# Decayed and state products in two halves with one buffer, thirteen result buffers, and the mask copy behind the normalisations, in a one-core attention and expert layer

## The chip, the core and the metric

The kernel runs on one core of a Trainium2 chip. The metric is the device time in microseconds; the times of before are three runs of one program. TensorE (PE) multiplies, with its weight loads (PEld) beside the products; VectorE (DVE), ScalarE (ACT) and GpSimd (POOL) work element by element; SyncE (SP) issues transfers. Each engine takes its instructions in the order in which the program lists them, and waits on semaphores.

## The reference, cut to what matters

One layer over 4 x 512 tokens of width 256: attention with 16 query heads on 4 key heads of 128, made of a causal softmax part and a gated linear part (a recurrence over tokens), then a residual and a normalisation, then a router that sends each token to 2 of 8 experts, a residual and a normalisation.

```python
qs = jax.nn.softmax(q.astype(jnp.float32), axis=-1)
ks = jax.nn.softmax(k.astype(jnp.float32), axis=-1)
gl = jax.nn.log_sigmoid(g.astype(jnp.float32)) / GATE_NORM
def step(S, inp):
    q_t, k_t, v_t, g_t = inp
    S = S * jnp.exp(g_t)[..., None] + k_t[..., None] * v_t[..., None, :]
    o_t = jnp.einsum('bhk,bhkv->bhv', q_t, S)
    return (S, o_t)
...
y = jnp.einsum('bhqk,bkhd->bqhd', attn, sv)
o = 0.5 * y + 0.5 * o_gla
```

## The kernel before

The attention part goes through 16 groups g (4 batches by 4 key heads), each with 4 query heads side by side. A group has four stages c = 0 to 3, one for each 128 tokens: 64 units u = 4g + c. Groups 8 to 15 carry router work beside the attention. There is no scheduler: the order on each engine is written out by hand, in a function `step(g, c)` for each engine, and semaphores tie the engines together. Stage c works ahead: it projects unit c + 2, prepares the gates and transposes of unit c + 1, and finishes unit c.

The linear part is worked out in chunks. `qd` holds queries and keys with their decay factors. TensorE transposes it into PSUM (`PR` for the queries, `MS` for the keys); ScalarE copies the queries to `qdT` (`qd_out`), VectorE the keys to `kdT` (`k_out`). There are two `qdT` buffers, taken in turn. Two products read them:

- the decayed product L593, `gla_matrix`: `kdT` by `qdT` into `OA`, once for each unit (64). VectorE then multiplies it by the causal mask into `am` (`mask_gla`, L1084).
- the state product L624, in `gather`: the state `U` by `qdT` into `OA`, for c > 0 (48), followed by the gathered products L631 of the values with the weights. ScalarE copies `OA` to `oT_hi` (`o_out`), VectorE makes the low half `oT_lo` (`o_low`), and only then may the next unit's L593 write `OA`.

Both are products of f32 tensors. The scores (L585), the projections (L518) and the output (L604) are already made from high and low halves: the high half is a copy of the value in type `F32R`, the low half the difference, and three products high by high, high by low and low by high are summed. On the state's way, VectorE writes `Ut` from `MS` (`update_state`), and ScalarE scales it to `U` and `Us` (`carry_state`).

In ScalarE's step the order is: `oT_hi`, `U` and `Us`, the exponentials of the scores (L841), of the gates, the copy of the projection, of the weights (`wT`), of the rotated queries (`rq_hi`), of `qdT`, the feature exponentials (L879, five) and the gate logarithms. In VectorE's: `oT_lo`, `Ut`, score maxima, for c > 0 the masked copy, the gate clamp `gc`, the weights' scaling `pr` in two pairs, output sum, maxima `nmx`, `wT`, the key copies, `rq_lo`, gates.

The experts come last: 39 pages of 128 tokens, whose results ScalarE copies to `yo` and GpSimd sends to memory. `yo` has five buffers in turn:

```python
def y_out(q):
    act.wait_ge(s_dn, q + 1)
    later(act, s_y[q % YO], 16 * (q // YO))
    nc.scalar.copy(yo[:, q % YO, :], OA[:, 0:HID]).then_inc(s_yo, 1)
```

Of the kernel before, what the change touches and what calls it, by code (L numbers as in the profile page):

```python
# [37 lines left out]
P128 = 128  # L38
# [31 lines left out]
YO = 5  # L70
# [18 lines left out]
def layer_kernel(nc, x_rows, x_cols, wqkv, wo_in, wgu, wdn, gate, rope_cos, rope_sin, cmat, cmask, slot_x, plane, out):  # L89
    with ExitStack() as ctx:  # L90
# [56 lines left out]
        qdT = sb("qdT", [P128, 2, GQ * P128], F32)  # L147
        kdT = sb("kdT", [P128, P128], F32)
# [7 lines left out]
        Ut = sb("Ut", [P128, D], F32)  # L156
# [5 lines left out]
        eabs = sb("eabs", [P128, D], F32)  # L162
# [57 lines left out]
        yo = eqkf[:, 0:YO * HID].rearrange("p (a n) -> p a n", a=YO)  # L220
        xTB = qdT[:, :, :].rearrange("p a b -> p (a b)")
# [45 lines left out]
        s_sc, s_nm, s_exp, s_rl, s_pn = (sem(n) for n in ("s_sc", "s_nm", "s_exp", "s_rl", "s_pn"))  # L267
        s_at, s_am, s_pt, s_wta, s_wtd = (sem(n) for n in ("s_at", "s_am", "s_pt", "s_wta", "s_wtd"))
# [231 lines left out]
        def _(pe):  # L500
            def project(g, c, between=None, at=3):

                u = C * g + c
                cc = c % C
                kv = kv_of(g, c)
                pe.wait_ge(s_xls, x_tile(g, c) + 1)

                later(pe, s_cp, u)
                later(pe, s_rqT, u - 1)
                if c > 2:  # L510
                    pe.wait_ge(s_rql, 3 * g + c - 2)
# [77 lines left out]
            def gla_matrix(g, c):  # L589
                u = C * g + c  # L590
                later(pe, s_oTl, u)
                pe.wait_ge(s_qdT, u + 1)
                pe.matmul(OA[:, :], kdT[:, :], qdT[:, c % 2, :], start=True, stop=True).then_inc(s_at, 1)  # L593
# [22 lines left out]
            def gather(g, c, has_next, k=None):  # L616

                u = C * g + c
                pe.wait_ge(s_am, u + 1)
                if k in TURN_AT:  # L620
                    pe.wait_ge(s_xe, TURN_AT[k] + 1)
                if c:
                    pe.wait_ge(s_U, 3 * g + c)
                    pe.matmul(OA[:, :], U[:, :], qdT[:, c % 2, :], start=True, stop=False)  # L624
                pe.wait_ge(s_v, u + 1)
                for j in range(c + 1):
                    if j < c:
# [192 lines left out]
        def _(act):  # L820
# [23 lines left out]
            def carry_state(g, c):  # L844
# [64 lines left out]
            def qd_out(g, c):  # L909
# [3 lines left out]
                later(act, s_o, u - 1)  # L913
                nc.scalar.copy(qdT[:, c % 2, :], PR[:, 512:1024]).then_inc(s_qdT, 1)
# [59 lines left out]
            def y_out(q):  # L974
                act.wait_ge(s_dn, q + 1)
                later(act, s_y[q % YO], 16 * (q // YO))
                nc.scalar.copy(yo[:, q % YO, :], OA[:, 0:HID]).then_inc(s_yo, 1)  # L977
# [84 lines left out]
        def _(dve):  # L1062
# [105 lines left out]
            def k_out(g, c):  # L1168
# [217 lines left out]
            def step(g, c, first=False, last=False, k=None):  # L1386
# [13 lines left out]
                if c:  # L1400
                    mask_gla(g, c)
# [7 lines left out]
                if c == 0:  # L1409
                    mask_gla(g, c)  # L1410
# [135 lines left out]
            k_out(0, 0)  # L1546
            feature_sums(0, 1)
# [66 lines left out]
        def _(pool):  # L1614
# [108 lines left out]
            def send_back(q):  # L1723
# [4 lines left out]
                                             yo[:, q % YO, :], None, bounds_check=2 * B * N - 1, oob_is_err=False).then_inc(s_y[q % YO], 16)  # L1728
# [93 lines left out]
```

## Time and profile before

| | |
|---|---|
| median of 3 runs | 942.73 us (941.15 to 943.13) |
| the profiled execution | 952.46 us, span 950.7 us |
| TensorE busy | 907.8 us, 95% of the span |
| VectorE busy | 675.1 us, 71% |
| ScalarE busy | 662.2 us, 70% |
| GpSimd busy | 635.6 us, 67% |
| mean granted clock of TensorE | 0.985 |

Busy time is the union of an engine's instructions; issuing and waiting don't count. The granted clock is the share of TensorE's full clock, 2.4 GHz; 0.5 is its other level, 1.2 GHz. The profiled execution took longer than the three timed runs, so sums from the trace are made against its own time.

### The profile page before, as it was taken

What the parts mean: (1) busy time and instruction counts of PE and PEld (TensorE: products, weight loads), DVE (VectorE), ACT (ScalarE), POOL (GpSimd) and SP (SyncE); (2) the same over time, 40 slices, a digit from 0 to 9 for tenths busy, and PEclk for the clock granted to TensorE, in tenths of its full rate; (3) what the DMA queues carried; (4) which work ended last, traced back from release to release, by engine and by line L of the source; (5) the groups of instructions that cost most, each with busy time, mean ns of one, the idle gap of its engine ahead of it and who ended that gap; (6) DMA issues with size and microseconds to landing.
All of it is one profiled execution on the core that took longest, in us unless ns stands there. A gap on an engine that the chain in (4) does not pass through costs nothing.

```text
span 950.7 us, 18329 instructions
## 1 busy us (share of the span) xinstructions
PE 907.8 (95%) x5145; PEld 714.4 (75%) x5145; DVE 675.1 (71%) x2010; ACT 662.2 (70%) x2147; POOL 635.6 (67%) x603
## 2 busy tenths in 40 slices
PE   7899999999999999999999999999999998888996
PEld 4677777777777777777777787787777766677895
DVE  4786877676767676767676969786887867573457
ACT  6677777777777777777676868677776766344656
POOL 6868686767565657777686757777676888444341
PEclk9899999999999999999999999999999999798999
DMA  7101100000000000700000001001002111133346
GB/s 261 34 12 29 29 24 1 6 13 7 1 0 0 0 0 7 212 24 1 1 2 1 1 1 43 1 2 32 1 17 104 61 39 57 52 111 101 108 139 210
DMA packets 30970, 41.48 MB, mean 44 GB/s; under 512 B 3230, under 2 KB 25631, under 8 KB 30624
## 3 DMA queue, kind: packets, MB, share of 16 engines
q1 hardware_dynamic: 27472, 31.98, 11.1%
q0 software_dynamic: 3408, 8.43, 2.5%
q8 instruction: 40, 0.66, 0.3%
q14 instruction: 50, 0.41, 0.1%
HBM read 24.72 MB, written 16.59 MB: 43 GB/s over the span
## 4 chain that ended last, share of the span: by engine, by line
PE 74%; DVE 11%; ACT 4%; issue 4%; POOL 3%; DMA 2%; another core or an unknown queue 1%; POOLq 0%; SPq 0%; DVEq 0%; ACTq 0%
PE PR L518 11%; PE OA L631 11%; PE S L585 9%; PE MS L604 8%; PE S L613 7%; PE OA L593 4%; PE S L731 4%; PE OA L624 3%; PE OA L748 3%; PE PR L558 3%; PE PR L564 3%; ACT eqk L879 2%; DVE S L1077 2%; POOL slot_x L1720 1%; DMA acc<-in_x_rows 1%
## 5 line engine op out<-in xcount | busy, mean ns | idle before, releaser
L1647 POOL TENSOR_TENSOR qd<-eqk,eg 128x512 f32<-128x512 f32 x63 | 74.9, 1189 | 142.6 <-issue 137.2
L631 PE MATMUL OA<-wT,V 128*128 128x512 f32 x320 | 149.8, 599 | 0.0
L841 ACT ACTIVATE S<-S,nm 128x128 f32<-128x128 f32 (+3 forms) x256 | 126.7, 495 | 9.6 <-DVE nm L1077 8.9
L1077 DVE CUSTOM_DVE_ANT_0 S<-S,maskb 128x128 f32<-128x128 f32 (+3 forms) x256 | 118.3, 518 | 16.1 <-PE S L585 12.3
L879 ACT ACTIVATE eqk<-qkv,nmx 128x128 f32<-128x128 f32 x320 | 124.3, 396 | 4.0 <-DVE nmx L1152 3.9
L1635 POOL TENSOR_TENSOR eqk<-eqk,rse 128x640 f32<-128x640 f32 x63 | 79.6, 1263 | 57.7 <-DVE rse L1195 37.0
L631 PEld LDWEIGHTS OA<-wT,V 128*128 128x128 f32 x320 | 60.2, 192 | 70.0 <-issue 70.0
L1111 DVE TENSOR_TENSOR pr<-S,rl 128x256 f32<-128x256 f32 (+3 forms) x128 | 105.6, 825 | 4.5
L1624 POOL TENSOR_TENSOR rp<-qkv,cos 128x640 f32<-128x640 f32 x64 | 99.6, 1557 | 6.7 <-ACT qkv L869 6.7
L1627 POOL TENSOR_TENSOR rp<-rp,rt 128x640 f32<-128x640 f32 x64 | 99.8, 1559 | 5.0
L604 PE MATMUL MS<-wo,oT_hi 128*128 128x256 f32 (+1 forms) x512 | 97.6, 289 | 4.1 <-DVE gc L1120 1.9
L1624 POOL TENSOR_TENSOR rt<-qkv,sin 128x640 f32<-128x640 f32 x64 | 99.5, 1555 | 0.0
L613 PE MATMUL S<-cm,pr 128*128 128x128 f32 x640 | 84.1, 280 | 7.5 <-DVE pr L1111 7.2
L900 ACT COPY wT<-S 128x512 f32<-128x512 f32 x96 | 51.9, 594 | 55.1 <-PE S L613 52.8
L604 PEld LDWEIGHTS MS<-wo,oT_hi 128*128 128x128 f32 x512 | 78.8, 190 | 10.2 <-DVE gc L1120 5.6
L613 PEld LDWEIGHTS S<-cm,pr 128*128 128x128 f32 x640 | 72.6, 143 | 12.1 <-DVE pr L1111 8.6
L518 PE MATMUL PR<-w_hi,ring_hi 128*128 128x512 f32 (+1 forms) x252 | 75.0, 379 | 1.0 <-ACT qkv L869 1.0
L1727 POOL DMA_INDIRECT plane<-eqk,back x39 | 38.1, 978 | 54.2 <-ACT eqk L977 44.3
L604 PE MATMUL MS<-wo,oT_lo 128*128 128x256 f32 (+1 forms) x256 | 72.2, 282 | 0.0
L585 PE MATMUL S<-KT_hi,rq_hi 128*128 128x256 f32 (+2 forms) x192 | 69.3, 361 | 2.7 <-DVE rq_lo L1187 2.4
L518 PE MATMUL PR<-w_hi,ring_lo 128*128 128x512 f32 (+1 forms) x252 | 71.3, 364 | 0.0
L593 PE MATMUL OA<-qdT,kdT 128*128 128x512 f32 x128 | 65.8, 595 | 2.2 <-DVE oT_lo L1069 2.2
(251 smaller groups left out, 2460.6 us busy)
## 6 DMA issues: line engine op xcount, KB each, us to landing
qkv<-slot_x SPq DMA_DIRECT2D x39, 129.0 KB
slot_x<-zero SPq DMA_DIRECT2D x3, 1290.0 KB, 14.5
stage<-in_wgu SPq DMA_DIRECT2D x8, 352.0 KB, 3.2
stage<-in_wqkv SPq DMA_DIRECT2D x6, 384.0 KB, 3.6
xraw<-in_x_cols SPq DMA_DIRECT2D x16, 128.0 KB, 2.4
acc<-in_x_rows SPq DMA_DIRECT2D x1, 2048.0 KB, 11.6
dn_w<-in_wdn SPq DMA_DIRECT2D x1, 2048.0 KB, 8.0
pr<-plane SPq DMA_DIRECT2D x8, 256.0 KB, 2.9
```

The lines of the kernel that those rows point to most:

```text
L518: last = pe.matmul(PR[:, a:b], x[:, cc, k, :], wq_cols(w, kv, k, a, b), start=(i == 0), stop=(i == len(steps) - 1))
L585: last = pe.matmul(S[:, h, 0:n], q[:, h * 128:(h + 1) * 128], k[:, 0:n], start=(i == 0), stop=(i == len(steps) - 1))
L593: pe.matmul(OA[:, :], kdT[:, :], qdT[:, c % 2, :], start=True, stop=True).then_inc(s_at, 1)
L604: last = pe.matmul(MS[:, 0:HID], o[:, h * 128:(h + 1) * 128], r, start=(i == 0), stop=(i == len(steps) - 1))
L613: last = pe.transpose(S[:, j, h * 128:(h + 1) * 128], pr[:, h, j * 128:(j + 1) * 128], ident)
L631: last = pe.matmul(OA[:, :], V[:, j, :], wT[:, j, :], start=(c == 0 and j == 0), stop=(j == c))
L841: nc.scalar.activation(S[:, h, 0:n], S[:, h, 0:n], ACT.Exp, bias=nm[:, h:h + 1], scale=-1.0, accum_out=ls[:, h:h + 1]).then_inc(s_exp, 1)
L879: last = nc.scalar.activation(eqk[:, par, h * 128:(h + 1) * 128], qkv[:, c % C, h * 128:(h + 1) * 128], ACT.Exp, bias=nmx[:, h:h + 1], sca ...
L1077: nc.vector.tensor_tensor_reduce(out=S[:, h, 0:n], in0=S[:, h, 0:n], in1=maskb[:, N - n:N], scale=-1.0, scalar=FAR, op0=ALU.add, op1=ALU.m ...
L1111: nc.vector.tensor_tensor(pr[:, h, 0:n], S[:, h, 0:n], rl[:, h].rearrange("p (h o) -> p h o", o=1) .to_broadcast([P128, 2, n]), ALU.mult). ...
L1624: nc.gpsimd.tensor_tensor(to.rearrange("p (h w d) -> p h w d", w=2, d=64), src, tab, ALU.mult).then_inc(s_rt, 1)
L1627: nc.gpsimd.tensor_tensor(rp[:, c % 2, :], rp[:, c % 2, :], rt[:, :], ALU.add).then_inc(s_rp, 1)
```

## The change

The decayed product and the state product are made from halves. ScalarE's copy of the queries becomes the high half `qd_hi` (type `F32R`), VectorE makes the low half `qd_lo` from `PR`; the keys get `kd_hi` and `kd_lo`; the state `U` gets `U_hi` (ScalarE) and `U_lo` (VectorE). The two halves take the space of the two `qdT` buffers, so there is one `qdT` instead of two, and `qd_out` waits for the product that read the unit before it. `Ut` and `U` become one tensor, as do `eabs` and `nabs`. `xTB`, a name for `qdT`'s space in the expert part, gets space of its own. The results of the expert pages get thirteen buffers, in the space of tensors that are no longer used. The masked copy goes behind both normalisations in every stage.

```diff
-YO = 5
+YO = 13
...
-        qdT = sb("qdT", [P128, 2, GQ * P128], F32)
-        kdT = sb("kdT", [P128, P128], F32)
+        with nc.sbuf_tensor("qdT", [P128, 2, GQ * P128], F32R) as qdT:
+            pass
+        xTB = sb("xTB", [P128, 2 * GQ * P128], F32)
+        kd_hi = sb("kd_hi", [P128, P128], F32R)
+        kd_lo = sb("kd_lo", [P128, P128], F32R)
...
-        Ut = sb("Ut", [P128, D], F32)
+        U_hi = sb("U_hi", [P128, D], F32R)
+        U_lo = sb("U_lo", [P128, D], F32R)
+        Ut = U
...
+                later(pe, s_qdl, u - 1)
...
-                pe.matmul(OA[:, :], kdT[:, :], qdT[:, c % 2, :], start=True, stop=True).then_inc(s_at, 1)
+                pe.wait_ge(s_kT, 3 * u + 3)
+                pe.matmul(OA[:, :], kd_hi[:, :], qd_hi, start=True, stop=False)
+                pe.matmul(OA[:, :], kd_lo[:, :], qd_hi, start=False, stop=False)
+                pe.wait_ge(s_qdl, u + 1)
+                pe.matmul(OA[:, :], kd_hi[:, :], qd_lo, start=False, stop=True).then_inc(s_at, 1)
...
-                    pe.wait_ge(s_U, 3 * g + c)
-                    pe.matmul(OA[:, :], U[:, :], qdT[:, c % 2, :], start=True, stop=False)
+                    pe.wait_ge(s_Uh, 3 * g + c)
+                    pe.matmul(OA[:, :], U_hi[:, :], qd_hi, start=True, stop=False)
+                    pe.matmul(OA[:, :], U_hi[:, :], qd_lo, start=False, stop=False)
+                    pe.wait_ge(s_Ul, 3 * g + c)
+                    pe.matmul(OA[:, :], U_lo[:, :], qd_hi, start=False, stop=False).then_inc(s_uq, 1)
...
+                act.wait_ge(s_U, 3 * g + c)
+                nc.scalar.copy(U_hi[:, :], U[:, :]).then_inc(s_Uh, 1)
...
-                later(act, s_o, u - 1)
-                nc.scalar.copy(qdT[:, c % 2, :], PR[:, 512:1024]).then_inc(s_qdT, 1)
+                if c == 1:
+                    act.wait_ge(s_at, u)
+                elif c:
+                    act.wait_ge(s_uq, 3 * g + c - 1)
+                nc.scalar.copy(qd_hi, PR[:, 512:1024]).then_inc(s_qdT, 1)
...
-                nc.vector.tensor_copy(kdT[:, :], MS[:, 128:256]).then_inc(s_kT, 1)
+                nc.vector.tensor_copy(kd_hi[:, :], MS[:, 128:256]).then_inc(s_kT, 1)
...
+                nc.vector.tensor_tensor(kd_lo[:, :], MS[:, 128:256], kd_hi[:, :].bitcast(F32), ALU.subtract).then_inc(s_kT, 1)
+
+            def qd_low(g, c):
+
+                u = C * g + c
+                dve.wait_ge(s_qdT, u + 1)
+                nc.vector.tensor_tensor(qd_lo, PR[:, 512:1024], qd_hi.bitcast(F32), ALU.subtract).then_inc(s_qdl, 1)
+
+            def state_low(g, c):
+
+                dve.wait_ge(s_Uh, 3 * g + c)
+                nc.vector.tensor_tensor(U_lo[:, :], U[:, :], U_hi[:, :].bitcast(F32), ALU.subtract).then_inc(s_Ul, 1)
...
-                if c:
-                    mask_gla(g, c)
...
                 normalise(g, c, 1)
-                if c == 0:
-                    mask_gla(g, c)
+                if c:
+                    state_low(g, c)
+                mask_gla(g, c)
...
                     k_out(g, c + 1)
                     q_low(g, c + 1)
+                    if c:
+                        qd_low(g, c + 1)
                 if c == 0:
                     prepare(g, c + 2)
+                    qd_low(g, c + 1)
                     o_low(g, c)
                     gate_out(g, c + 2)
```

Two places show what the engines do now. The first is on VectorE, in stage 0 to 1 of the second group, from the output sum to `oT_lo`. Before:

```order
L1143 SCALAR_TENSOR_TENSOR acc<-MS,acc 128x256 [waits s_op]
L1160 TENSOR_TENSOR wT<-S,am 128x512 [waits s_o,s_am,s_pt]
L1177 CAST KT_hi<-MS 128x128 [waits s_at,s_sc,s_trk]
L1178 COPY kdT<-MS 128x128
L1180 TENSOR_TENSOR KT_lo<-MS,KT_hi 128x128 [waits s_kT]
L1187 TENSOR_TENSOR rq_lo<-PR,rq_hi 128x512 [waits s_rqT]
L1152 TENSOR_REDUCE nmx<-qkv 128x5 [waits s_eq,s_cp]
L1069 TENSOR_TENSOR oT_lo<-OA,oT_hi 128x512 [waits s_oT]
```

The same place now:

```order
L1163 SCALAR_TENSOR_TENSOR acc<-MS,acc 128x256 [waits s_op]
L1180 TENSOR_TENSOR wT<-S,am 128x512 [waits s_o,s_am,s_pt]
L1197 CAST KT_hi<-MS 128x128 [waits s_at,s_sc,s_trk]
L1198 CAST kd_hi<-MS 128x128
L1200 TENSOR_TENSOR KT_lo<-MS,KT_hi 128x128 [waits s_kT]
L1202 TENSOR_TENSOR kd_lo<-MS,kd_hi 128x128 [waits s_kT]
L1220 TENSOR_TENSOR rq_lo<-PR,rq_hi 128x512 [waits s_rqT]
L1172 TENSOR_REDUCE nmx<-qkv 128x5 [waits s_eq,s_cp]
L1208 TENSOR_TENSOR qdT<-PR,qdT 128x512 [waits s_qdT]
L1089 TENSOR_TENSOR oT_lo<-OA,oT_hi 128x512 [waits s_oT]
```

The low half of the keys and that of the decayed queries (L1208) stand between the key copies and `oT_lo`.

The second is on ScalarE, from the state copies of stage 1 of the second group to the feature exponentials. Before:

```order
L850 ACTIVATE U<-Ut,eg 128x128 [waits s_o,s_eg,s_kvr]
L853 ACTIVATE Us<-U,eg 128x128 [waits s_U]
L833 CAST wo<-stage 128x512 [waits s_job1]
L841 ACTIVATE S,ls<-S,nm 128x256 [waits s_nm] x4
L861 ACTIVATE eg<-gc 128x130 [waits s_gc]
L862 ACTIVATE eg<-gc 128x128
L869 COPY qkv<-PR 128x768 [waits s_v,s_proj]
L900 COPY wT<-S 128x512 [waits s_pt,s_o]
L907 CAST rq_hi<-PR 128x512 [waits s_sc,s_trq]
L914 COPY qdT<-PR 128x512 [waits s_o,s_trd]
L879 ACTIVATE eqk,se<-qkv,nmx 128x128 [waits s_re,s_qd,s_mx]
```

The same place now:

```order
L865 ACTIVATE U<-U,eg 128x128 [waits s_o,s_eg,s_kvr]
L867 CAST U_hi<-U 128x128 [waits s_U]
L870 ACTIVATE Us<-U,eg 128x128 [waits s_U]
L848 CAST wo<-stage 128x512 [waits s_job1]
L856 ACTIVATE S,ls<-S,nm 128x256 [waits s_nm] x4
L878 ACTIVATE eg<-gc 128x130 [waits s_gc]
L879 ACTIVATE eg<-gc 128x128
L886 COPY qkv<-PR 128x768 [waits s_v,s_proj]
L917 COPY wT<-S 128x512 [waits s_pt,s_o]
L924 CAST rq_hi<-PR 128x512 [waits s_sc,s_trq]
L934 CAST qdT<-PR 128x512 [waits s_uq,s_trd]
L896 ACTIVATE eqk,se<-qkv,nmx 128x128 [waits s_re,s_qd,s_mx]
```

The high half of the state is a new copy ahead of `Us`, and the copy of `qdT` waits for `s_uq`, the end of the same stage's state product, where it had waited for `s_o` of an earlier unit.

## Rows read from the trace of the kernel before

**Rows 1.** The page: busy time of the engines; shares of the chain that ended last

```profile
PE 907.8 (95%) x5145; PEld 714.4 (75%) x5145; DVE 675.1 (71%) x2010; ACT 662.2 (70%) x2147; POOL 635.6 (67%) x603
...
PE 74%; DVE 11%; ACT 4%; issue 4%; POOL 3%; DMA 2%; another core or an unknown queue 1%; POOLq 0%; SPq 0%; DVEq 0%; ACTq 0%
```

**Rows 2.** Stretches: us, PE, PEld, DVE, ACT, POOL busy (count), granted clock, DMA share, GB/s

```profile
20.00:70.00 50.00, 43.86 (x242) 34.49 (x241) 37.60 (x93) 34.88 (x109) 37.55 (x34) 0.93 0.10 29
...
270.00:320.00 50.00, 49.86 (x285) 38.53 (x284) 36.70 (x109) 37.12 (x125) 30.89 (x29) 1.00 0.00 0
...
880.00:900.00 20.00, 20.00 (x116) 17.09 (x115) 7.81 (x32) 13.12 (x46) 7.79 (x8) 1.00 0.38 113
```

**Rows 3.** Groups of instructions on TensorE: shape, count, busy us, mean ns, idle

```profile
L593 PE MATMUL OA<-qdT,kdT 128*128 128x512 f32 x128 | 65.8, 595 | 2.2 <-DVE oT_lo L1069 2.2
```

**Rows 4.** Order of time on TensorE in a plain group: start, duration in us, operation

```profile
268.36 1.05 PE L585 MATMUL S<-k0T,rqT 128*128 128x128 f32 x8
...
278.68 1.02 PE L593 MATMUL OA<-qdT,kdT 128*128 128x512 f32 x2
...
285.62 1.02 PE L624 MATMUL OA<-qdT,U 128*128 128x512 f32 x2
...
290.51 1.02 PE L593 MATMUL OA<-qdT,kdT 128*128 128x512 f32 x2
...
295.55 1.53 PE L613 MATMUL S<-cm,pr 128*128 128x128 f32 x12
...
298.01 1.02 PE L624 MATMUL OA<-qdT,U 128*128 128x512 f32 x2
298.87 2.74 PE L631 MATMUL OA<-wT,V 128*128 128x512 f32 x6
...
301.58 0.47 PE L585 MATMUL S<-KT_hi,rq_hi 128*128 128x512 f32 x1
301.89 0.39 PE L585 MATMUL S<-KT_lo,rq_hi 128*128 128x512 f32 x1
302.12 0.40 PE L585 MATMUL S<-KT_hi,rq_lo 128*128 128x512 f32 x1
...
307.95 0.50 PE L604 MATMUL MS<-wo,oT_hi 128*128 x2
...
316.60 1.05 PE L585 MATMUL S<-k0T,rqT 128*128 128x128 f32 x8
```

**Rows 5.** Order of time on VectorE in the same group

```profile
276.22 0.28 DVE L1180 TENSOR_TENSOR KT_lo<-MS,KT_hi 128x128 fp32r<-128x128 f32 x1
276.41 0.68 DVE L1187 TENSOR_TENSOR rq_lo<-PR,rq_hi 128x512 fp32r<-128x512 f32 x1
...
277.76 0.69 DVE L1069 TENSOR_TENSOR oT_lo<-OA,oT_hi 128x512 fp32r<-128x512 f32 x1
...
289.60 0.69 DVE L1069 TENSOR_TENSOR oT_lo<-OA,oT_hi 128x512 fp32r<-128x512 f32 x1
...
294.54 0.96 DVE L1111 TENSOR_TENSOR pr<-S,rl 128x768 f32<-128x768 f32 x1
...
305.68 0.69 DVE L1084 TENSOR_TENSOR am<-OA,cm 128x512 f32<-128x512 f32 x1
...
307.62 0.28 DVE L1120 TENSOR_SCALAR gc<-MS 128x130 f32<-128x130 f32 x1
```

**Rows 6.** Order of time on ScalarE in the same group

```profile
285.69 0.59 ACT L914 COPY qdT<-PR 128x512 f32<-128x512 f32 x1
...
289.00 0.57 ACT L826 CAST oT_hi<-OA 128x512 fp32r<-128x512 f32 x1
...
291.15 0.40 ACT L853 ACTIVATE Us<-U,eg 128x128 f32<-128x128 f32 x1
291.46 0.54 ACT L841 ACTIVATE S<-S,nm 128x384 f32<-128x384 f32 x1
```

**Rows 7.** Order of time on TensorE in a router group, ahead of the output product

```profile
502.78 0.61 PE L650 MATMUL MS<-gate_w,x1T 128*128 128x8 f32 x4
```

More of the change, by code:

```diff
@@ L161, in layer_kernel @@
         nabs = sb("nabs", [P128, D], F32)
-        eabs = sb("eabs", [P128, D], F32)
+        eabs = nabs
         lnp = sb("lnp", [P128, D], F32)
@@ L219, in layer_kernel @@
         hT = am[:, :].rearrange("p (a n) -> p a n", a=2)
-        yo = eqkf[:, 0:YO * HID].rearrange("p (a n) -> p a n", a=YO)
-        xTB = qdT[:, :, :].rearrange("p a b -> p (a b)")
+        yo = [x[:, i * HID:(i + 1) * HID] for x, n in ((eqkf, 5), (V[:, :, :].rearrange("p a b -> p (a b)"), 2), (x1T, 2), (rt, 2), (rqT, 2)) for i in range(n)]
+        qd_hi, qd_lo = qdT[:, 0, :], qdT[:, 1, :]
         numbers = cm[:, tile_at:tile_at + NT]
@@ L267, in layer_kernel @@
         s_sc, s_nm, s_exp, s_rl, s_pn = (sem(n) for n in ("s_sc", "s_nm", "s_exp", "s_rl", "s_pn"))
+        s_qdl, s_uq, s_Uh, s_Ul = (sem(n) for n in ("s_qdl", "s_uq", "s_Uh", "s_Ul"))
         s_at, s_am, s_pt, s_wta, s_wtd = (sem(n) for n in ("s_at", "s_am", "s_pt", "s_wta", "s_wtd"))
@@ L714, in turn_x @@
                     pe.wait_ge(s_qdT, NU)
+                    pe.wait_ge(s_qdl, NU)
                     pe.wait_ge(s_rql, 3 * NG)
@@ L976, in y_out @@
                 later(act, s_y[q % YO], 16 * (q // YO))
-                nc.scalar.copy(yo[:, q % YO, :], OA[:, 0:HID]).then_inc(s_yo, 1)
+                nc.scalar.copy(yo[q % YO], OA[:, 0:HID]).then_inc(s_yo, 1)
             def norm2(t):
@@ L1177, in k_out @@
                 nc.vector.tensor_copy(KT_hi[:, a], MS[:, 0:128]).then_inc(s_kT, 1)
-                nc.vector.tensor_copy(kdT[:, :], MS[:, 128:256]).then_inc(s_kT, 1)
+                nc.vector.tensor_copy(kd_hi[:, :], MS[:, 128:256]).then_inc(s_kT, 1)
                 dve.wait_ge(s_kT, 3 * u + 1)
-                nc.vector.tensor_tensor(KT_lo[:, a], MS[:, 0:128], KT_hi[:, a].bitcast(F32), ALU.subtract).then_inc(s_kT, 1)
+                nc.vector.tensor_tensor(KT_lo[:, a], MS[:, 0:128], KT_hi[:, a].bitcast(F32), ALU.subtract)
+                dve.wait_ge(s_kT, 3 * u + 2)
+                nc.vector.tensor_tensor(kd_lo[:, :], MS[:, 128:256], kd_hi[:, :].bitcast(F32), ALU.subtract).then_inc(s_kT, 1)
[6 more added lines that the diff above has]
+                nc.vector.tensor_tensor(U_lo[:, :], U[:, :], U_hi[:, :].bitcast(F32), ALU.subtract).then_inc(s_Ul, 1)
             def q_low(g, c):
@@ L1546, in _ @@
             k_out(0, 0)
+            qd_low(0, 0)
             feature_sums(0, 1)
@@ L1727, in send_back @@
                 nc.gpsimd.indirect_dma_start(plane, bass.IndirectOffsetOnAxis(ap=back[:, q:q + 1], axis=0),
-                                             yo[:, q % YO, :], None, bounds_check=2 * B * N - 1, oob_is_err=False).then_inc(s_y[q % YO], 16)
+                                             yo[q % YO], None, bounds_check=2 * B * N - 1, oob_is_err=False).then_inc(s_y[q % YO], 16)
             for c in range(2):
```

## The prediction

> **What bounds the kernel now.** I read the page first [rows 1]: TensorE is busy for 907.8 of 950.7 us, and 74% of the chain that ended last is TensorE's. Then the busy time by stretches [rows 2]: from 270 to 320 us TensorE works 49.86 of 50 us at a granted clock of 1.00, while VectorE has 36.70 and ScalarE 37.12. So in the attention part what TensorE is spared is time won, as long as nobody keeps it waiting. Averages of 75% don't say whether anybody will; the order of time does. I took one plain group without router work (its four stages c = 0 to 3 run from 268.36 to 316.60) and followed the three engines through it [rows 4 to 6]. The reader is to see there how little stands between two chains. In stage 1, VectorE works without a pause from `KT_lo` (276.22) through `oT_lo` (277.76, 0.69 long, so done at 278.45), and TensorE takes up the decayed product L593 at 278.68, which must wait for `oT_lo`. In stage 1 to 2, ScalarE works without a pause from the copy of `qdT` (285.69) to the copy of `oT_hi` (289.00); `oT_lo` follows at 289.60 and is done at 290.29, and L593 starts at 290.51. Both chains end some 0.2 us before TensorE would notice them. These are the places where the change adds work.
>
> **What TensorE wins.** A product L593 or L624 is two passes: 298.01 to 298.87 is 0.86 us, and one pass lasts 595 ns in the groups [rows 3, 4]. In halves it is three passes of the kind of the scores, whose 512 columns start 0.23 us apart (301.89 to 302.12) [rows 4]: 0.68 us. So 0.18 us per product. There are 64 decayed products and 48 state products: 112 x 0.18 = 20.2 us. The first halved pass behind short transposes shows its weight load: 301.58 to 301.89 is 0.31 against 0.23 [rows 4]. If that also holds behind the transposes that precede the state product, 48 x 0.08 = 3.8 us go back; I count it, its other bound is 0. The Trainium skill (TensorE: Matmul & The Clock Gate, Back-to-back issue gap) gives 216 ns for isolated 512-column matmuls and about 131 ns for a sustained stream of them. By 216 the saving would be 112 x 0.21 = 24 us, by 131 it would be 52 us; the spacing of 0.23 in this trace decides against the second.
>
> **What is added, stage by stage of the plain group.** Times are those of before, a plus is a shift against them.
>
> *Stage 1.* Between the key copies and `oT_lo`, VectorE gets the low half of the keys, 0.19 us like `KT_lo` (276.22 to 276.41), and, in the order shown above, the low half of the decayed queries, 0.60 like `rq_lo` (276.41 to 277.01) [rows 5]. `oT_lo` is then done at 279.26 and L593 starts about 0.06 later, +0.64. Less the 0.18 saved it is over at +0.46. Score maxima, exponentials and weights follow; the new copy `U_hi` on ScalarE lies between them (about 0.3, as `Us` takes: 291.15 to 291.46 [rows 6]). I get +0.5 at the state product (285.62).
>
> *Stage 1 to 2.* With one `qdT`, ScalarE may not overwrite it before the state product has been through. That product starts at 286.12; its third pass ends 0.08 + 2 x 0.23 + 0.39 later, 287.05, and ScalarE starts at 287.15. Before, it would have started at 285.69 + 0.5 = 286.19. So 0.96 us are put into a chain that has no pause: `oT_hi` moves from 289.00 to 290.46, `oT_lo` is over at 291.75, and L593 goes at 291.81 instead of 290.51 [rows 4 to 6]: +1.30. Queued behind the waiting copy are the feature exponentials and the gate logarithms; SyncE and GpSimd gain no wait that shows here.
>
> *Stage 2.* L593 is over at +1.12. The exponentials (291.46) start at +1.77, since `U_hi` lies before them; four of about 0.56 end at 295.45, reciprocal and scaling (0.96, the row at 294.54) bring the weights to 296.75, where they were ready for 295.55: +1.25 for TensorE. The mask copy that now stands behind them (0.69 long at 305.68, 0.6 of it in the way of what follows) takes nothing off here, because ScalarE is last [rows 4 to 6]. Less 0.18 and plus 0.08 for the state product: +1.15 into stage 3.
>
> *Stage 3.* The same late copy moves the score maxima by +1.92. Here the mask copy does stand in the way now and goes: the gate clamp moves from 307.62 to 307.62 + 1.92 - 0.6 = 308.94, and the output product L604 from 307.95 to 309.28 [rows 4, 5]. TensorE alone would be there at +0.97. So +1.33, and +1.23 at the group's end.
>
> *Stage 0.* ScalarE waited there for TensorE anyway and takes up the lateness; L593 gives 0.18.
>
> One plain group: 1.23 - 0.18 = +1.05 us. Without the delays that I only infer (0.36 at the clamp, 0.13 at the weights, 0.16 of exposed loads) it is +0.4. The eight last groups have router work, and small matmuls (502.78, four in up to 0.5 us [rows 7]) before L604, which cover part of the wait for the clamp; I take +0.75 for them.
>
> **The result buffers.** Thirteen instead of five release ScalarE in the expert part. But TensorE works 20.00 of 20 us there [rows 2]; only where the eight sends of the second set stand ahead of the results' own sends could the sixth page wait, for under 1 us. I take -0.5, with 0 as the other bound. The other renamed buffers cost nothing: they are read by the same engine in order.
>
> **The sum.** 8 x 1.05 + 8 x 0.75 - 0.5 = +13.9 us. The profiled execution took 952.46 us, 9.73 more than the median of the runs, 942.73. So 966.4 for a profiled one, and with the same difference 956.6; I say 957. The 20.2 us saved are in this sum; the waits take 34 us.
>
> **Rivals.** *TensorE stays the bound.* If ScalarE and VectorE had more slack than the rows show, the gain would be 20.2 - 3.8 + 0.5 = 16.9 us: 926. It decides at about 0.2 us of slack per chain; the pauses in ScalarE's and VectorE's rows (37 of 50 us busy) speak for it, but they lie behind TensorE's work, not in these two chains. 12%. *Half of it.* The two waits are right, but the later ones don't add up, because the mask copy is out of VectorE's way and the halved passes come without exposed loads: +0.4 or less per group, and with one of the two insertions absorbed even about -0.4. That is 936 to 949. 20%. *VectorE becomes the bound in the router groups.* It gains 0.19 + 0.60 + 0.2 us per stage; where router steps fill its pauses all of it lands on TensorE: 32 stages, a third of them, 10 us more: 967. 15%. *The clock.* From 20 to 70 us, with waits of 1 to 3 us in it, the mean granted clock was 0.93; in the plain stretch, with almost none, 1.00 [rows 2]. Should waits of 0.4 to 0.9 us bring it to 0.97, 6% of 720 us would run at half speed, +22 us: 979. The Trainium skill (the same page, A second HAM failure mode) names many short idle times between matmul groups as such a cause. Nothing in this trace shows it for waits under 1 us. 4%. The forecast has the remaining 49%.
>
> **How the numbers follow.** The forecast's own range is 949 to 964, by +0.4 per group and by +1.05 in all groups with a few us of VectorE. For 8 times in 10, I go down to 940, which leaves out the first rival and a part of the second, and up to 969, which leaves out the clock. A change under 0.2% (1.9 us) can't be told from none. Faster by more: 12% and some 5% of the second rival. Within: 4%. Slower: 79%.
>
> **What would show it.** Right: three passes 0.23 us apart for each product; ScalarE idle for about 0.5 us or more before every `qdT` copy of stages 1 to 3, ended by the state product; TensorE waiting for `oT_lo` before L593 in stages 1 and 2, 0.4 to 0.9 us each; in stage 3 a wait for the clamp; a plain group of 49.3 instead of 48.25 us. Wrong: the plain group at 47 us and no such waits; `oT_hi` starting as soon after the gathered products as before; a clock under 1.00 in the plain groups.

## The result and the profile after

The changed kernel takes 971.66 us (median of 4 runs, 968.22 to 974.97) where the kernel before takes 942.93 beside it: ratio 1.0308, 95% interval 1.027 to 1.0347. It is slower, as forecast, but by 28.7 us instead of 14, and outside the range. The profiled execution took 971.36 us, so here the profile and the median agree.

The page of the changed kernel, against [rows 1]:

```profile
PE 895.2 (92%) x5257; PEld 728.1 (75%) x5257; DVE 765.2 (79%) x2186; ACT 675.0 (70%) x2195; POOL 638.3 (66%) x603
```

TensorE's busy time fell by 12.6 us, and the kernel got 28.7 longer: work went away, waits came. Part of the 12.6 belongs to the one profiled execution of before: e7 (below), which runs before's products in a profiled execution as fast as its median, has 900.1 us, so only 4.9 of them are the change's. VectorE gained 90.1 us. The adds that I knew of (64 x 0.19, 64 x 0.60, 48 x 0.20) make 60. Thirty microseconds of VectorE's time are therefore unexplained on the first line of the page. The stretches of [rows 2], after:

```profile
20.00:70.00 50.00, 43.25 (x256) 34.98 (x257) 42.30 (x107) 35.40 (x111) 38.13 (x34) 1.00 0.08 24
270.00:320.00 50.00, 47.79 (x285) 38.68 (x284) 41.23 (x112) 36.52 (x122) 31.02 (x29) 1.00 0.00 0
880.00:900.00 20.00, 19.98 (x122) 18.42 (x121) 10.45 (x39) 10.72 (x35) 14.98 (x16) 1.00 0.56 164
```

The clock is at its full level in the plain stretch, so the rival of the clock is out. TensorE now idles 2.2 of 50 us there. Its order of time in a plain group (start, duration; in brackets the idle time before it and what ended that), against [rows 4]:

```profile
273.69 1.05 PE L592 MATMUL S<-k0T,rqT 128*128 128x128 f32 x8
...
284.44 0.50 PE L601 MATMUL OA<-qdT,kd_hi 128*128 128x512 f32 x1 [0.22 <-DVE oT_lo L1089]
...
291.43 0.48 PE L635 MATMUL OA<-qdT,U_hi 128*128 128x512 f32 x1
291.75 0.39 PE L636 MATMUL OA<-qdT,U_hi 128*128 128x512 f32 x1
291.98 0.40 PE L638 MATMUL OA<-qdT,U_lo 128*128 128x512 f32 x1
292.21 0.59 PE L645 MATMUL OA<-wT,V 128*128 128x512 f32 x1
...
297.44 0.50 PE L601 MATMUL OA<-qdT,kd_hi 128*128 128x512 f32 x1 [1.04 <-DVE oT_lo L1089]
297.77 0.39 PE L602 MATMUL OA<-qdT,kd_lo 128*128 128x512 f32 x1
298.00 0.40 PE L604 MATMUL OA<-qdT,kd_hi 128*128 128x512 f32 x1
298.23 0.38 PE L554 MATMUL MS<-gl,cm 128*128 128x128 f32 x2
...
315.08 0.50 PE L615 MATMUL MS<-wo,oT_hi 128*128 x2 [0.64 <-DVE gc L1140]
...
323.59 1.05 PE L592 MATMUL S<-k0T,rqT 128*128 128x128 f32 x8
```

The group takes 49.90 us instead of 48.24, +1.66; I had forecast +1.05. The three passes are there, 0.23 apart, with the exposed first load (0.32 to the second pass) of the state product. The decayed product shows the same exposed load after a wait, which I had not counted. The forecast wait for the gate clamp in stage 3 is there too, 0.64 at the output product (315.08). ScalarE, against [rows 6]:

```profile
292.46 0.59 ACT L934 CAST qdT<-PR 128x512 fp32r<-128x512 f32 x1 [1.07 <-PE OA L638]
...
295.77 0.57 ACT L841 CAST oT_hi<-OA 128x512 fp32r<-128x512 f32 x1
...
305.77 0.58 ACT L934 CAST qdT<-PR 128x512 fp32r<-128x512 f32 x1 [0.76 <-PE OA L638]
...
309.07 0.57 ACT L841 CAST oT_hi<-OA 128x512 fp32r<-128x512 f32 x1
```

The forecast wait of ScalarE is there, 1.07 and 0.76 us for a forecast 0.96, and `oT_hi` starts 3.31 us behind the copy, as before (285.69 to 289.00): the chain has no pause that takes anything off. A third wait, before the copy for the next group, falls into time in which ScalarE waited for TensorE anyway. The chain of waits sums it over the whole run (us in total, times, longest):

```profile
ACT qdT L934 <- PE OA L638: 51.3, 47, 4.6
...
PE OA L601 <- DVE oT_lo L1089: 18.7, 33, 2.3
```

And here is what I had not foreseen, in the same group, two places where VectorE and GpSimd work at once (read the end of each GpSimd row against the end of the VectorE row behind it):

```profile
288.76 1.28 POOL L1683 TENSOR_TENSOR qd<-eqk,eg 128x512 f32<-128x512 f32 x1 [0.67 <-issue]
...
288.99 1.19 DVE L1213 TENSOR_TENSOR U_lo<-U,U_hi 128x128 fp32r<-128x128 f32 x1
...
295.38 1.26 POOL L1671 TENSOR_TENSOR eqk<-eqk,rse 128x640 f32<-128x640 f32 x1 [0.27 <-DVE rse L1228]
295.90 0.88 DVE L1235 SCALAR_TENSOR_TENSOR gl<-qkv,lnp 128x128 f32<-128x128 f32 x1 [0.69 <-ACT lnp L909]
...
296.70 0.68 DVE L1089 TENSOR_TENSOR oT_lo<-OA,oT_hi 128x512 fp32r<-128x512 f32 x1
```

`U_lo` ends at 290.18, 0.14 us after GpSimd's product (290.04); `gl` ends at 296.78, again 0.14 after GpSimd's (296.64). Both operations read two operands from SBUF. `oT_lo`, with an operand in PSUM, takes 0.68 to 0.69 in all 64 places, whatever GpSimd does. And it matters what GpSimd runs. Beside its `TENSOR_SCALAR`, which reads one tensor, `gl` is not held up:

```profile
627.30 1.23 POOL L1744 TENSOR_SCALAR acc<-acc,mv,rstd 128x256 f32<-128x256 f32 x1
627.75 0.29 DVE L1235 SCALAR_TENSOR_TENSOR gl<-qkv,lnp 128x128 f32<-128x128 f32 x1 [0.69 <-ACT lnp L909]
```

The row of `U_lo` over the run (minimum, median, maximum in ns):

```profile
L1213 DVE TENSOR_TENSOR U_lo<-U,U_hi x48: 281/874/4165, 36.5 to 839.0; 128x128 fp32r<-128x128 f32 x48
```

and its group from 20 to 830 us (count, busy us, mean ns):

```profile
L1213 DVE TENSOR_TENSOR U_lo<-U,U_hi 128x128 fp32r<-128x128 f32 x47 | 45.4, 965 | 0.0
```

That covers the missing time: 47 of them take 45.4 us, where 281 ns each would make 13. I had put 0.2 us. The longest stands in a late router group, where VectorE gets no turn through four GpSimd instructions:

```profile
767.08 1.10 POOL L1683 TENSOR_TENSOR qd<-eqk,eg 128x512 f32<-128x512 f32 x1
767.56 4.17 DVE L1213 TENSOR_TENSOR U_lo<-U,U_hi 128x128 fp32r<-128x128 f32 x1
...
768.12 0.45 POOL L1687 TENSOR_TENSOR qd<-eqk,eg 128x128 f32<-128x128 f32 x1
...
768.54 1.54 POOL L1660 TENSOR_TENSOR rp<-qkv,cos 128x640 f32<-128x640 f32 x1
...
770.05 1.52 POOL L1660 TENSOR_TENSOR rt<-qkv,sin 128x640 f32<-128x640 f32 x1
771.65 0.68 DVE L1104 TENSOR_TENSOR am<-OA,cm 128x512 f32<-128x512 f32 x1
```

In 46 of the other places too the next GpSimd instruction follows without a gap, and there `U_lo` is done 0.15 us after the end of the first one. Why it got no turn here is not shown.

The Trainium skill (SBUF — State Buffer, Who interferes with whom) says that a VectorE instruction with two inputs in SBUF contends with a GpSimd instruction that reads SBUF, and calls what they share an exclusive lock. The rows agree where GpSimd runs a `TENSOR_TENSOR`, with 0.14 us from its end to VectorE's. They disagree beside its `TENSOR_SCALAR`, which reads SBUF as well and holds nobody up (`gl` at 627.75, 0.29 us). That a wait goes on across four GpSimd instructions is more than the page says.

The groups by stretches of the trace (us; from one first score product `S<-k0T,rqT` to the next; sums for several groups; "rest" is from the start of group 15 to the end, and the 17.5 to 18.6 us ahead of group 0 are left out). A kernel's name is that of its experiment below.

| kernel | groups 0-7 | one plain group (4-7, mean) | 8-11 | 12-14 | rest |
|---|---|---|---|---|---|
| before | 394.9 | 48.22 | 198.9 | 154.0 | 184.8 |
| changed | 405.1 | 49.86 | 204.1 | 167.9 | 173.8 |
| e4 buffers and mask | 390.5 | 47.79 | 197.1 | 152.3 | 175.9 |
| e7 buffers | 393.6 | 48.21 | 198.8 | 153.9 | 176.0 |
| e8 wait alone | 410.3 | 50.61 | 206.6 | 156.7 | 175.6 |
| e1 U_lo early | 404.6 | 49.76 | 202.2 | 161.1 | 172.1 |
| e12 GpSimd behind gl | 401.8 | 49.21 | 203.5 | 165.8 | 173.3 |
| e15 e1 and e12 | 401.7 | 49.14 | 202.1 | 162.1 | 172.4 |
| e9 gl behind oT_lo | 406.3 | 49.73 | 207.9 | 163.6 | 174.0 |
| e3 oT_lo first | 406.4 | 49.83 | 203.4 | 165.2 | 171.6 |
| e2 two high buffers | 390.6 | 47.53 | 200.0 | 161.8 | 174.1 |
| e6 two high, U_lo early | 389.4 | 47.49 | 197.9 | 154.6 | 175.9 |
| e5 e1, e2 and e3 | 390.1 | 47.41 | 197.5 | 154.1 | 176.2 |

The rest of 184.8 us belongs to the one profiled execution of before, which was 9.7 us above its median; e7 and e4 show what that part normally takes. So the loss of 28.7 us lies in the attention part: +10.2 in the first eight groups, +5.2 in the next four, +13.9 in groups 12 to 14, less some 2 us in the rest (173.8 for 176.0). One row is to be read with care: the profiled execution of e1 took 959.91 us, 4.7 less than its median.

### The profile page after: what moved, and what is told of

Read it like the earlier page. It is cut to its first block and busy times, and to the rows that moved or that the text cites. A ratio compares the mean times of both kernels' runs of the same rounds, so it can differ in the third digit from the quotient of the medians.

```text
span 968.9 us, 18823 instructions
## 1 busy us (share of the span) xinstructions
PE 895.2 (92%) x5257; PEld 728.1 (75%) x5257; DVE 765.2 (79%) x2186; ACT 675.0 (70%) x2195; POOL 638.3 (66%) x603
## 5 line engine op out<-in xcount | busy, mean ns | idle before, releaser
L624 PE MATMUL S<-cm,pr 128*128 128x128 f32 x640 | 81.5, 274 | 8.7 <-DVE pr L1131 8.7
L624 PEld LDWEIGHTS S<-cm,pr 128*128 128x128 f32 x640 | 70.4, 140 | 12.4 <-DVE pr L1131 11.4
L934 ACT CAST qdT<-PR 128x512 fp32r<-128x512 f32 x64 | 37.6, 587 | 55.0 <-PE OA L638 51.3
L525 PE MATMUL PR<-w_hi,ring_hi 128*128 128x512 f32 (+1 forms) x252 | 68.4, 353 | 1.0 <-ACT qkv L886 1.0
L525 PE MATMUL PR<-w_lo,ring_hi 128*128 128x512 f32 (+1 forms) x252 | 66.0, 343 | 0.0
L525 PE MATMUL PR<-w_hi,ring_lo 128*128 128x512 f32 (+1 forms) x252 | 64.5, 337 | 0.0
```

Source lines behind the costliest of these rows:

```text
L624: last = pe.transpose(S[:, j, h * 128:(h + 1) * 128], pr[:, h, j * 128:(j + 1) * 128], ident)
```

## The experiments

Each was timed beside the kernel before on the same chip; its median was 941.4 to 942.4. The differences given below are of medians, most of them against the changed kernel's 971.66 (968.22 to 974.97), which was timed at another time. Taken against before instead, each beside its own (28.7 for the changed kernel), e1's 7.1 us become 6.5, e12's 7.1 become 5.6, e15's 11.9 become 10.4 and e2's 23.8 become 23.3.

| label | us | ratio to before, 95% interval |
|---|---|---|
| e1_ulow_early | 964.59 | 1.0246 (1.0218 to 1.0275) |
| e2_two_high | 947.85 | 1.0058 (1.0044 to 1.0072) |
| e3_olow_first | 966.67 | 1.0268 (1.0245 to 1.0292) |
| e4_ring_mask_only | 936.36 | 0.9936 (0.9922 to 0.995) |
| e5_all_three | 938.51 | 0.9961 (0.9945 to 0.9977) |
| e6_high_early | 939.64 | 0.9977 (0.9966 to 0.9988) |
| e7_ring_only | 941.74 | 0.9999 (0.999 to 1.0008) |
| e8_wait_only | 968.61 | 1.028 (1.0267 to 1.0293) |
| e9_gate_behind | 974.33 | 1.0344 (1.033 to 1.0358) |
| e10_all_four | 953.93 | 1.0128 (1.0113 to 1.0144) |
| e11_before_gate | 943.92 | 1.0021 (1.0012 to 1.003) |
| e12_gate_then_features | 964.59 | 1.0238 (1.0217 to 1.0259) |
| e13_all_and_gate | 937.69 | 0.9956 (0.9942 to 0.997) |
| e14_before_and_gate | 934.97 | 0.9933 (0.992 to 0.9945) |
| e15_no_overlap | 959.74 | 1.0198 (1.0184 to 1.0211) |

### The wait for the one buffer

**e2_two_high.** The high half gets two buffers and ScalarE its old condition. The low half keeps one, and the wait for it moves to VectorE. (The space comes from router tables, and two result buffers less.)

```
-                if c == 1:
-                    act.wait_ge(s_at, u)
-                elif c:
-                    act.wait_ge(s_uq, 3 * g + c - 1)
-                nc.scalar.copy(qd_hi, PR[:, 512:1024]).then_inc(s_qdT, 1)
+                later(act, s_o, u - 1)
+                nc.scalar.copy(qd_hi[c % 2], PR[:, 512:1024]).then_inc(s_qdT, 1)
```

> The high half of qdT has two buffers again; the low half keeps one, and VectorE waits for the state product before it writes the low half. Eleven result buffers instead of thirteen. Theory of the prediction (the one-buffer wait in ScalarE's chain, 0.76 to 1.07 us in three stages of each group, is the larger half of the loss): the wait before the copies of qdT goes, oT_hi starts some 0.9 us sooner, 10 to 16 us off, 956 to 962. Rival (VectorE's added work would have held TensorE as long anyway): the wait on ScalarE goes, the wait for oT_lo stays, at most 5 us off.

Measured: 947.85, 23.8 us off, more than either theory gave. The plain group falls to 47.53, below the 48.22 of before. Its stretch and its waits:

```profile
270.00:320.00 50.00, 49.47 (x305) 41.04 (x305) 40.74 (x112) 37.34 (x123) 32.97 (x31) 1.00 0.00 0
```

```profile
PE OA L602 <- DVE oT_lo L1087: 7.6, 21, 1.7
```

TensorE is busy 49.47 of 50 us again. VectorE is as busy as in the changed kernel (40.74 for 41.23), so its work alone was not what held TensorE in the plain groups.

**e8_wait_only.** The other way round: the kernel before, whole products and two buffers, with only the changed kernel's condition in front of the copy.

```
-                later(act, s_o, u - 1)
+                if c == 1:
+                    act.wait_ge(s_at, u)
+                elif c:
+                    act.wait_ge(s_uq, 3 * g + c - 1)
                 nc.scalar.copy(qdT[:, c % 2, :], PR[:, 512:1024]).then_inc(s_qdT, 1)
```

> The kernel before, with its two buffers for qdT and its whole products, but with the wait of the changed kernel before each copy into them: ScalarE waits until the state product, or in stage 1 the decayed one, of the stage before has been through. No instruction is added. Theory (this wait is the largest part of the loss, since the plain group fell by 2.3 us when it was taken away): 14 to 30 us slower than before, 956 to 972. Prediction as it stood (0.96 us in a chain without pause, +0.8 for TensorE in one or two places of a group): 10 to 16 us slower. Rival (it costs only together with VectorE's added work): under 5 us slower.

Measured: 968.61, 26.5 us slower. Nothing but a wait was added. ScalarE's order of time in its plain group:

```profile
294.61 0.59 ACT L918 COPY qdT<-PR 128x512 f32<-128x512 f32 x1 [0.95 <-PE OA L625]
...
297.91 0.57 ACT L827 CAST oT_hi<-OA 128x512 fp32r<-128x512 f32 x1
...
308.35 0.59 ACT L918 COPY qdT<-PR 128x512 f32<-128x512 f32 x1 [0.91 <-PE OA L625]
...
311.66 0.57 ACT L827 CAST oT_hi<-OA 128x512 fp32r<-128x512 f32 x1
```

Two waits, each with its 3.3 us chain behind it, and the group is 2.4 us longer: they add up, since each late `oT_hi` also makes the next state product late. The 2.4 are more than the two waits: in this trace `gl` takes 0.88 us in stages 1 and 2 of the group too, where before had 0.54 and 0.29. The wait, with what it brings about, is nearly as large as the whole loss; the rest of the change, gains and losses taken together, adds 2 to 3 us to it.

### VectorE beside GpSimd

**e1_ulow_early.** `U_lo` is made behind the score maxima, where in 43 of 48 places no GpSimd instruction is running when it starts.

```
+                if c:
+                    state_low(g, c)
                 clamp_first = c in (1, 2)
...
                 normalise(g, c, 1)
-                if c:
-                    state_low(g, c)
```

> Only the subtraction that makes U_lo is moved, from behind the last normalisation to behind the score maxima. In the trace of the changed kernel it takes 965 ns on average, 281 at the least, and ends 0.15 us after GpSimd's product qd<-eqk,eg in nearly every one of its 48 places. Theory (VectorE waits there for GpSimd's instruction to end, and the time matters): U_lo near 0.28 us in most places, VectorE some 30 us less busy, the key transposes no longer late, and 4 to 10 us off the whole, 962 to 968. Rival (the stretch lies beside other work): U_lo short, but the time within 1.5 us of the changed kernel's 971.7. Second rival (the length is the operation's own): U_lo stays at 0.7 to 1.2 us.

Measured: 964.59, 7.1 us off.

```profile
L1213 DVE TENSOR_TENSOR U_lo<-U,U_hi x48: 244/281/2995, 33.4 to 826.3; 128x128 fp32r<-128x128 f32 x48
```

The median falls from 874 to 281 ns; the length was not the operation's own. Most of the gain stands in groups 12 to 14 (167.9 to 161.1, in an execution faster than the median); a plain group gains 0.10 only. What TensorE was spared is its wait for the output sum `acc`, which VectorE makes behind `U_lo`. With `U_lo` late it is, over the whole run (us in total, times, longest), in the changed kernel and in e2:

```profile
PE MS L575 <- DVE acc L1163: 6.6, 6, 2.7
```

```profile
PE MS L576 <- DVE acc L1161: 7.9, 7, 2.8
```

With `U_lo` early it is 0.6 us, in e1 as in e6.

**e9_gate_behind.** `gl` behind `oT_lo` in stages 1 and 2.

```
                 if c > 1:
                     o_low(g, c - 1)
+                    if not (last and c >= 3):
+                        gate_out(g, c + 1)
...
                     feature_sums(g, c + 2)
-                    gate_out(g, c + 2)
+                    if c == 3:
+                        gate_out(g, c + 2)
```

> The changed kernel with VectorE's gate operation gl put behind oT_lo instead of ahead of it in stages 1 and 2; nothing else. With the one-buffer wait, gl starts while GpSimd's eqk<-eqk,rse runs and takes 0.88 us there instead of 0.29, so oT_lo, which TensorE waits for, starts 0.3 us later in two stages: that is 0.62 of the 0.61 us by which the plain group was longer than predicted. Theory: 0.3 + 0.3 from the stretch and 0.2 + 0.2 from the place, 0.6 to 1.0 us less in a plain group, 8 to 15 us in all, 957 to 964. Rival (gl is then what the gate sums wait for): no gain or a loss, 970 to 975.

Measured: 974.33, higher by 2.7, with an interval that overlaps that of the changed kernel (1.033 to 1.0358 for 1.027 to 1.0347). In the traces the plain group gained 0.13 (49.73), groups 8 to 11 lost 3.8 and groups 12 to 14 gained 4.3. The theory fell in this form: the move takes the stretch away but puts `gl` in front of the state. That this is what costs, I argue only. The run left order and stretch mixed, so another kernel had to part them.

**e12_gate_then_features.** VectorE's order stays; GpSimd waits for `gl` before its product.

```
                 pool.wait_ge(s_re, u + 1)
+                pool.wait_ge(s_gl, u + 1)
```

> The changed kernel, where GpSimd waits for VectorE's gate operation gl before its product eqk<-eqk,rse. VectorE's order stays as it is. Theory (gl is stretched by GpSimd's product, and what stands behind it on VectorE, oT_lo and the state, is on the path): gl takes 0.28 in every stage, oT_lo starts 0.3 us sooner in two stages, a plain group goes from 49.9 to 49.3, 963 to 967 in all. Rival, from moving gl behind oT_lo, where the plain group gained 0.2 only: the stretch is mostly beside other work, 49.7 and 969 to 971. Second rival (GpSimd's later product delays the features and the transposes): slower than 972.

Measured: 964.59, 7.1 us off; the plain group 49.21, 0.65 less, as forecast.

```profile
295.02 0.29 DVE L1235 SCALAR_TENSOR_TENSOR gl<-qkv,lnp 128x128 f32<-128x128 f32 x1 [0.69 <-ACT lnp L909]
295.48 1.26 POOL L1672 TENSOR_TENSOR eqk<-eqk,rse 128x640 f32<-128x640 f32 x1 [1.25 <-DVE gl L1235]
295.50 0.69 DVE L1089 TENSOR_TENSOR oT_lo<-OA,oT_hi 128x512 fp32r<-128x512 f32 x1 [0.18 <-ACT oT_hi L841]
```

One wait more on GpSimd, and the whole kernel is faster: `gl` takes 0.29, and `oT_lo` starts 0.48 behind it instead of 0.80.

**e15_no_overlap.** Both edits.

> The same wait in the kernel that makes U_lo behind the score maxima (964.6): both stretched operations of VectorE are out of GpSimd's way. If they cost separately, 964.6 less what the wait gives alone, 957 to 961, and the late router groups, where gl took up to 3.0 us, come down from 54.7 to 53. If one hides behind the other, 963 to 965.

Measured: 959.74, 11.9 off for 7.1 and 7.1 alone. They mostly add up. Groups 12 to 14 stay at 162.1, 54 each, where 53 was expected: what is left of their loss isn't `gl`.

### VectorE's order in stage 0

**e3_olow_first.**

```
                 if c == 0:
                     prepare(g, c + 2)
-                    qd_low(g, c + 1)
                     o_low(g, c)
+                    qd_low(g, c + 1)
```

> In stage 0 to 1 VectorE makes oT_lo before the low half of the decayed queries instead of behind it. Theory of the prediction: the decayed product may start 0.60 us sooner, its third pass then waits about 0.14 for the low half, so 0.4 us in each of 16 groups, 4 to 7 us off, 965 to 968. Rival (another chain ends there at the same time, since the trace after shows only 0.22 us of waiting for oT_lo at that place): 0 to 3 us off.

Measured: 966.67, 5.0 off, which the number of the theory names, though the interval overlaps that of the changed kernel (1.0245 to 1.0292 for 1.027 to 1.0347). Its mechanism is not borne out: the plain group is as long as it was (49.83 for 49.86), as the rival said, and the gain lies in groups 12 to 14 (165.2) and behind them (171.6). Why it lies there I did not find out.

### The other two parts of the change

**e4_ring_mask_only** and **e7_ring_only** are the kernel before with these parts alone. The mask's edit (e4; the buffers' is in the diff of the change):

```
-                if c:
-                    mask_gla(g, c)
...
                 normalise(g, c, 1)
-                if c == 0:
-                    mask_gla(g, c)
+                mask_gla(g, c)
```

> The kernel before with thirteen result buffers and with the masked copy behind the normalisations, and nothing else of the change. The prediction took the buffers for -0.5 us and the masked copy for no gain as long as VectorE isn't late: 942 to 943. Rival (the masked copy is late for the output product now): 2 to 6 us slower, 945 to 949. Second rival (the buffers are worth more than 0.5): 938 to 941.

> The kernel before with thirteen result buffers alone, to split the 6.0 us that buffers and masked copy gave together. If the masked copy gave it (the plain group went from 48.2 to 47.8 us in that run, 15 x 0.4 = 6), this one takes 942 and the expert part is as long as before. If the buffers gave it, 936 to 938.

Measured: 936.36 and 941.74. The thirteen buffers give nothing that can be measured. The masked copy behind the normalisations gives 5.4 us, 0.43 in each plain group: all three guesses about e4 were wrong. In a plain group the gate clamp of stage 3 starts 39.26 us behind the group's start in the trace of before and 38.44 in e4's, and the output product that waits for it 39.60 and 39.25. This part of the change is a gain by itself.

### Together

**e5_all_three** (e1, e2 and e3) and **e6_high_early** (e1 and e2):

> The changed kernel with the three edits of the experiments before it together: two buffers for the high half, U_lo made behind the score maxima, oT_lo ahead of the low half in stage 0. If they take away different waits, they add up: 971.7 - 23.8 - 7.1 - 5.0 = 936. If the chains overlap (the two last edits save VectorE time that is no longer needed once ScalarE is early), 941 to 946. Under 938 it would beat the kernel before, and TensorE would work nearly without a pause in the plain group (47 us instead of 48.2).

> The same without the edit of stage 0: two buffers for the high half and U_lo early. If VectorE's waits behind GpSimd cost as much here as with one buffer, 947.9 - 7 = 941. If they cost more, since VectorE is what TensorE waits for once ScalarE is early, 935 to 939. If they are hidden, 947.

Measured: 938.51 and 939.64. `U_lo`'s place is worth 8.2 us here (947.85 to 939.64), and groups 12 to 14 are at 154.6, what they took before; the order in stage 0 gives 1.1 more at most, within the runs' scatter.

**e10_all_four** and **e11_before_gate** add the move of `gl`:

> The same move of gl in the kernel that has two buffers for the high half, U_lo early and oT_lo first in stage 0 (938.5). There ScalarE is early again and gl mostly takes its 0.29 us. If VectorE still sets the end in some groups, 934 to 937, level with the kernel before with masked copy and buffers (936.4) or better. If the gates are hidden there, 938 to 939. A loss, 940 and over, would say that gl is wanted sooner than oT_lo.

> The same move of gl in the kernel before with thirteen buffers and the masked copy behind the normalisations (936.4), whole products. TensorE has 0.2 us of slack against oT_lo there, so no gain is expected: 936 to 937. If oT_lo is late in the router groups, 933 to 935.

Measured: 953.93 (+15.4 against e5) and 943.92 (+7.6 against e4). With `gl` behind `oT_lo` both kernels lose, and both have ScalarE early. TensorE doesn't wait longer for `gl` itself: from e5 to e10 its waits for the weights `pr` grow (3.4 to 6.4 us in groups 0 to 7) and those for the clamp at the output product (0.8 to 4.2 in groups 12 to 14). What lies between the move and these waits is not shown.

**e13_all_and_gate** and **e14_before_and_gate** add e12's wait on GpSimd:

> The same wait in the kernel with two buffers for the high half, U_lo early and oT_lo first in stage 0 (938.5). gl's stretch there sums to 16.2 us of VectorE's time. If VectorE sets the end, 932 to 936, which would beat the kernel before with masked copy and buffers (936.4); if not, 938 to 939.

> The same wait in the kernel before with thirteen buffers and the masked copy behind the normalisations (936.4), whole products. TensorE is what ends last in its plain groups, so 936 to 937 there; the stretch of gl sums to 11.4 us, most of it beside TensorE's work, and at most 3 us can come back in the router groups: 933 to 937.

Measured: 937.69 and 934.97, in each case within the interval of the kernel without the wait. Where ScalarE is early, there is less to win: `gl` is over 0.6 us long in 8 of 64 places in the trace of before, in the changed kernel's in 21. The fastest are the two with whole products, thirteen buffers and the late masked copy, 935 to 936; with halved products the best is 938. In a plain group the halves do win 0.4 us (47.41 in e5's trace for 47.79 in e4's). In groups 8 to 11 they lose 0.4 in all, in 12 to 14 1.9.

## Why the prediction was right in sign and wrong in size

**The mechanism.** The wait in ScalarE's chain, put there by the single `qdT`, is the main cause, as forecast; e2 and e8 show it from both sides (-23.8 and +26.5). The waits that the prediction listed are in the trace, the first one for `oT_lo` smaller (0.22 for 0.4 at the least).

**The step that failed: the price of VectorE's operations with two operands in SBUF.** I took `U_lo` for 0.2 us by its size and left `gl` at its length of before, a term that I put at nothing. `U_lo` took 0.95 on average, up to 4.17, and `gl` 0.88 in two stages of the plain group, since both run beside a GpSimd `TENSOR_TENSOR`. Worth 7.1 us (e1), with `gl`'s part 11.9 (e15; 10.4 against before beside it), of the 14.8 by which the forecast was too low. With both out of the way the kernel takes 959.74, 2.7 from the forecast of 957, though not all of it by the forecast's sum: groups 12 to 14 still lose 8.1 us there, for 2.3 forecast, and groups 0 to 7 lose 6.8 for 8.4.

In the plain group the failed step can be seen alone, since e12 takes the stretch of `gl` away. Shifts against before, from the group's first score product, in us:

| place | forecast | changed | e12 |
|---|---|---|---|
| stage 2, `oT_hi` | +1.46 | +1.44 | +1.45 |
| stage 2, `oT_lo` | +1.46 | +1.77 | +1.46 |
| stage 2, decayed product | +1.30 | +1.60 | +1.29 |
| stage 3, gate clamp | +1.32 | +1.80 | +1.16 |
| stage 3, output product | +1.33 | +1.80 | +1.17 |
| the group | +1.05 | +1.66 | +1.02 |

ScalarE's chain is right to 0.02 us. The forecast breaks between `oT_hi` and `oT_lo`, where `gl` stands. Without the stretch it holds to 0.03 in stage 2 and for the group, and to 0.16 in stage 3. There is some luck in it: the second wait of ScalarE was 0.76 and not 0.96, and the added loads of the decayed product were left out.

The two waits of ScalarE were in the forecast. It moved the score maxima of stage 3 by 1.92, twice the single wait, and took 0.6 off because the masked copy no longer stands before the clamp; in the changed kernel `oT_lo` of stage 3 is 2.41 late and the clamp 1.80, so these 0.6 are there. e8 has the masked copy in its old place and whole products, nothing is taken off, and its group is 2.4 longer. My expectation for e8 from "the prediction as it stood", 10 to 16 us, was less than the prediction's own chain gives without that 0.6. What the prediction missed about the masked copy is that it gains where VectorE is not late as well (e4, 5.4 us).

**The router groups.** Forecast +6.0 for eight; measured +19.1 for seven of them, and this is where most of the missing time lies. The wait alone makes +10.4 of it (e8: 8 to 11 +7.7, 12 to 14 +2.7). I had given them less than the plain groups because small matmuls cover part of a wait; in groups 8 to 11 they cover little (e8: +1.9 a group for 2.4). Groups 12 to 14 lost 13.9. With the wait gone they take 161.8 (e2), with `U_lo` early 161.1 (e1, an execution faster than its median), without both 154.6 (e6). So each of the two costs some 7 us there, and the rival "VectorE becomes the bound in the router groups" was right about the place. Its mechanism was added work that lands on TensorE. With ScalarE early this holds for a small part: e6 has all that work and loses 2.3 us against e4 in 12 to 14 and 0.7 in 8 to 11. With ScalarE late it is more: e1 is 4.4 us above e8 in 12 to 14, which has the wait and none of the work. What those 4.4 us consist of stays open, and so does what holds groups 12 to 14 of e15 at +8.1.

**TensorE's saving.** Forecast 20.2 less 3.8. A state product takes 0.78 (291.43 to 292.21), where the forecast had 0.76. A decayed product takes 0.79 where it has waited (297.44 to 298.23), not 0.68: its first load is exposed too. The median length of its first pass, 496 ns, says that this is so in over half of the 64. TensorE's busy time on the page, with e7's 900.1 for the kernel before, fell by 4.9 us where 16.4 had been forecast.

**Buffers, clock, sum.** The buffers were put at -0.5; their ratio of 0.9999 (0.999 to 1.0008) is no change, within 0.9 us. The clock stayed up. The 9.73 us between the profiled execution of before and its median were rightly taken off.

**A correction.** In the description of the change I gave `xTB` a space of its own; it shares that of the new `qdT`. No number hangs on it.

## What to carry to other kernels

Before a second buffer is given up, follow the producer's chain from its write to the next thing the bound engine waits for: if it has no pause, every stage of the loop pays the whole wait, and two waits in one iteration add up. Price an added VectorE operation by where its operands lie and by what GpSimd does at that moment, not by its size, and look also at the operations that a new wait moves beside GpSimd's; a kernel gained 6 to 7 us by making GpSimd wait. And when a change is made of parts, time each alone: this one hid a gain of 5.4 us, the late masked copy, under a loss of 34.

## What the hardware showed that I had not expected

Of the VectorE operations with two SBUF operands I followed two, `U_lo` and `gl`. When one of them starts while GpSimd runs a `TENSOR_TENSOR` on whole tiles, with more than 0.35 us of it to go, it ends 0.14 to 0.17 us after that instruction, whatever its own size: in all 73 such places of the changed kernel's trace but two, which waited on through further GpSimd instructions (4.17 us for an operation of 0.28, and 3.01 for `gl` at 778.26). Beside GpSimd's `TENSOR_SCALAR` with one tensor operand, `acc<-acc,mv,rstd`, neither waited for its end: 74 places in the 17 traces with more than 0.35 us of it to go, 0.26 to 0.54 us long, 0.29 in the median. With one operand in PSUM, `oT_lo` keeps its 0.68 us beside all of them.

A 512-column pass of the halved products that follows a wait or a short transpose on TensorE holds the next one off for 0.31 to 0.34 us instead of 0.23, at the full clock: 33 decayed products behind a wait for `oT_lo`, 45 state products behind the transposes into `MS`.
